# Three of four gather groups of the second pair placed between the first layer tiles, and another order for the last two norms

## What was changed

Of the sixteen indirect transfers of the second pair, which stood on POOL ahead of the layer tiles, four stay there; the other twelve go into the "late" place of steps 0, 1 and 2, four in each. The combine and the statistics of those two sequences move to the "mid" place of the next step, and their norm1 stages and transposes follow half a step to a step later. For the last pair of the last layer the norm stages take earlier places, both transposes come before the first `hidden`, and three `l1_` stages of the last sequences change places.

```diff
     experts(SLOT_TILES + 2 - at[0])
-    for b in second:
-        put("gather", b, 0)
-        put("gather", b, 1)
+
+    put("gather", U, 0)
     for name in ("att_T", "project0"):
         for b in second:
             put(name, b)
@@
     linear(0, 0, 2, "late")
+    for s in range(3):
+        at_step(s, "late", "gather", U + (s + 1) // 2, (s + 1) % 2)
     for b in second:
         u = b - U
-        at_step(u + 1, "late", "combine", b)
-        at_step(u + 1, "late", "norm1_stats", b)
-        at_step(u + 2, "late", "norm1_power", b)
-        at_step(u + 3, "early", "norm1", b)
-        at_step(u + 3, "late", "state_T", b, 0)
+        at_step(u + 2, "mid", "combine", b)
+        at_step(u + 2, "mid", "norm1_stats", b)
+        at_step(u + 3, "early", "norm1_power", b)
+        at_step(u + 3, "late", "norm1", b)
+        at_step(u + 4, "early", "state_T", b, 0)
@@
                 at_step(s + 1, "early", "shift", p * U + u, l)
+                if (l, p) == (L - 1, PAIRS - 1):
+
+                    at_step(s + 1, "early", "norm_stats", p * U + u, l)
+                    at_step(s + 1, "early" if u else "late", "norm_power", p * U + u, l)
+                    at_step(s + 1, "late", "norm_h", p * U + u, l)
+                    if u:
+                        for i in range(U):
+                            at_step(s + 1, "early" if i == 0 else "late", "normed_T", p * U + i, l)
+                    continue
                 at_step(s + 1, "late", "norm_stats", p * U + u, l)
                 at_step(s + 2, "early", "norm_power", p * U + u, l)
                 at_step(s + 2, "mid", "norm_h", p * U + u, l)
@@
                              (s + 2, "early", (("l1_feat", 1),)), (s + 2, "late", (("l1_kv", 0), ("l1_num", 0))),
-                             (s + 3, "early", (("l1_kv", 1),)), (s + 3, "late", (("l1_num", 1), ("l1_oT", 0))),
-                             (s + 4, "early", (("l1_oT", 1),)), (s + 4, "late", (("l1_out", 0),)), (s + 5, "early", (("l1_out", 1),))):
+                             (s + 3, "early", (("l1_kv", 1),)), (s + 3, "late", (("l1_oT", 0),)),
+                             (s + 4, "late", (("l1_out", 0), ("l1_num", 1))), (s + 5, "early", (("l1_oT", 1),)),
+                             (s + 5, "late", (("l1_out", 1),))):
```

## The computation

```python
# B, N, D = 4, 512, 128
xn = layernorm(x)
x = x + linear_attention0(xn) + experts(xn)       # 8 experts, each token uses 2
xn = layernorm(x)
x = x + linear_attention1(xn) + layers(xn)        # 2 layers
# experts: out[token] = sum over its 2 experts of gate * (gelu(h @ W1[e] + b1[e]) @ W2[e] + b2[e] + x)
def layer(x):
    h = shift_token(x)                            # half of the columns come from the token before
    q, k, v = split(h @ wqkv)                     # 8 heads of 64
    q, k = rotary_xpos(l2norm(q) * qs, l2norm(k) * ksc)
    x = x + local_attention(q, k, v) @ wo         # windows of 64 tokens, and the window before
    h = layernorm(shift_token(x)) * lg + lb
    a, g = split(h @ w1 + b1)
    return x + (a * gelu(g)) @ w2 + b2
```

## Baseline

| | before |
|---|---|
| time, median of 3 runs | 693.53 us (692.77 to 694.32) |
| profiled execution: its own time, and its span in the profile | 697.47 us, 695.7 us |
| PE, busy and share of the span | 595.3 us, 86% |
| DVE | 461.4 us, 66% |
| ACT | 380.9 us, 55% |
| POOL | 376.3 us, 54% |
| mean granted TensorE clock | 0.956 |
| chain that ended last: PE, DVE, issue, POOL, ACT | 58%, 16%, 9%, 8%, 7% |

### One profiled run, no edit

The page is one execution under the profiler, slowest core; times in us unless marked ns, Lnnn a source line. Parts: engine busy times, 40 slices in busy tenths (PEclk is TensorE's granted clock), DMA queues, the critical chain, the costliest instruction groups (busy, mean ns, idle before and its releaser), DMA issues.

```text
span 695.7 us, 13707 instructions
## 1 busy us (share of the span) xinstructions
PE 595.3 (86%) x5096; PEld 449.7 (65%) x5096; DVE 461.4 (66%) x930; ACT 380.9 (55%) x690; POOL 376.3 (54%) x248
## 2 busy tenths in 40 slices
PE   3557888986988847669999999999999999998876
PEld 3355778876977724546776766666657667576754
DVE  5876673371597223786898895688965889764263
ACT  4236645368545416336777674766656667646331
POOL 4482235004771285446999784589745898633010
PEclk9978999999999968888999999999999999999999
DMA  9934468576784110000110110100100111001001
GB/s 278 311 111 142 115 187 231 141 198 181 189 252 115 58 49 16 1 15 17 32 33 17 32 29 5 25 19 22 33 16 16 25 24 27 22 13 51 1 1 31
DMA packets 41148, 53.62 MB, mean 77 GB/s; under 512 B 5061, under 2 KB 29434, under 8 KB 41082
## 3 DMA queue, kind: packets, MB, share of 16 engines
q1 hardware_dynamic: 39034, 48.54, 25.0%
q0 software_dynamic: 2048, 4.20, 2.0%
HBM read 36.09 MB, written 9.18 MB: 65 GB/s over the span
## 4 chain that ended last, share of the span: by engine, by line
PE 58%; DVE 16%; issue 9%; POOL 8%; ACT 7%; DMA 2%; SPq 0%; DVEq 0%; POOLq 0%; ACTq 0%
PE ps L1529 10%; PE ps L1706 6%; PE ps L1682 4%; PE ps L1674 4%; PE ps L1746 4%; PE ps L1794 3%; PE ps L1951 3%; PE ps L1938 3%; PE ps L1939 3%; PE ps L1774 3%; PE ps L1624 3%; PE ps L1712 3%; POOL slot_rows L810 2%; POOL arena L821 2%; DVE arena L1126 2%
## 5 line engine op out<-in xcount | busy, mean ns | idle before, releaser
L1529 PE MATMUL ps<-cst,arena 128*128 128x128 f32 x782 | 121.0, 286 | 44.6 <-DVE arena L1213 10.4
L1529 PEld LDWEIGHTS ps<-cst,arena 128*128 128x128 f32 x782 | 92.0, 146 | 74.9 <-issue 33.4
L840 POOL TENSOR_TENSOR rn<-ssq,cst 128x16 f32<-128x16 f32 x32 | 92.8, 2901 | 42.9 <-DVE ssq L1369 41.5
L847 POOL TENSOR_TENSOR arena<-arena,rn 128x1024 f32<-128x1024 f32 x32 | 72.2, 2256 | 44.9 <-DVE arena L1360 42.4
L834 POOL TENSOR_TENSOR arena<-arena,tabs 128x512 f32<-128x512 f32 x64 | 88.2, 1400 | 4.8 <-ACT arena L935 4.8
L800 POOL TENSOR_TENSOR arena<-arena 128x1152 f32<-128x1152 f32 x14 | 30.4, 2194 | 78.9 <-DVE arena L1213 50.6
L1351 DVE TENSOR_TENSOR arena<-arena,tabs 128x1024 f32<-128x1024 f32 x32 | 45.2, 1411 | 32.4 <-ACT arena L935 32.3
L1706 PE MATMUL ps<-wqkv,arena 128*128 128x512 f32 x128 | 62.7, 614 | 3.5 <-ACT arena L923 2.6
L935 ACT ACTIVATE arena<-ps 128x1024 f32<-128x1024 f32 x32 | 32.8, 1025 | 54.8 <-PE ps L1706 54.8
L1005 ACT ACTIVATE arena<-ps,arena 128x128 f32<-128x128 f32 x184 | 52.4, 369 | 13.1 <-PE ps L1674 12.7
L1682 PE MATMUL ps<-arena 128*128 128x128 f32 x368 | 52.9, 290 | 3.2 <-ACT arena L1011 3.1
(11 more groups left out here) (191 smaller groups left out, 1296.9 us busy)
## 6 DMA issues: line engine op xcount, KB each, us to landing
arena<-in_pack SPq DMA_DIRECT2D x46, 515.0 KB, 3.9
arena<-arena SPq DMA_DIRECT2D x56, 130.0 KB, 2.2
slot_rows<-arena SPq DMA_DIRECT2D x2, 1472.0 KB, 11.8
arena<-slot_rows SPq DMA_DIRECT2D x46, 64.0 KB
out_rows<-arena SPq DMA_DIRECT2D x46, 64.0 KB, 3.5
wqkv<-in_L_ffn_wqkv SPq DMA_DIRECT2D x1, 1536.0 KB
x<-in_x SPq DMA_DIRECT2D x4, 256.0 KB, 4.8
out<-x SPq DMA_DIRECT2D x4, 256.0 KB, 2.5
```

Source lines behind the costliest of these rows:

```text
L840: g.tensor_tensor(rn[:, b % 2], ssq[:, b % 2], mhalf, ALU.pow).then_inc(rn_ready, 1)
L847: g.tensor_tensor(qk, qk, bc(rn[:, b % 2], 2, D1), ALU.mult).then_inc(rotated, 1)
L1529: return nc.tensor.transpose(dst, src, ident)
```

## Timing with the edit

The edit cost 1.1% of the run time.

The changed kernel takes 700.71 us (median of 4 runs, 697.75 to 704.10), the kernel before 693.15 us beside it: a ratio of 1.0106, 95% interval 1.0076 to 1.0135. The change makes the kernel 1.1% slower.

The account below looks back on a forecast made before the run. It took POOL to bound the kernel ahead of the layer tiles and the in-order lists in the first layer steps; 8.5 + 5 + 0.5 = 14 us off 693.5 gave 679.5 us, range 674.5 to 687.

Parts of the forecast that it names:

- The gathers' way out of the front: Ahead of the layer tiles: twelve gather instructions (14.9 us) leave POOL's list; only ScalarE's 8.55 us wait counts, 8.5 us won.
- The other batches of gathers: Steps after the first: two later batches delay the inverse norms about 10 us but remove two waits; 5 us gained.
- two POOL waits of 18.1 us: First layer steps: POOL waited 9.19 us for a rotation and 8.92 us for norm1; both were to go.
- VectorE's share: Steps 2 and 3: VectorE's combine, statistics and norm1 hold them near 13 us, losing about 3 of 8 us.
- freeing the last norm from its place behind the first hidden stage: At the end: TensorE's 1.81 us idle ahead of that norm's transposes goes, linear attention stages move in; 0.5 us won.
- The strongest way to be slower: Gather batches delay each tile by 5 us, over 15 us back against 8.5 won: about 701 us; slower had chance 0.05.

## Afterwards

### Why the prediction was wrong

The prediction summed 8.5 us won at the front, 5 us in the following steps and 0.5 us at the end to 14 us faster, 679.5 us; the kernel became 7.6 us slower, 700.71 against 693.15 us. The main cause is not the moved gathers but two other moves of the same change: in the traces step 0 won 7.6 us, and steps 4 to 6 lost 9.9 and the end 5.4. (A step is the time from one tile's query and key projection to the next tile's; PSUM is the memory that TensorE writes its results to, in numbered banks.) The transposes of the second pair's states, now early in steps 4 and 5, hold back the scores, the first matmuls of a tile's attention, through a PSUM bank that both write: with these transposes late in their step and the end as before, the kernel took 686.29 us, 8.2 us less than with them early (694.49 us). And the new order at the end costs 5.4 us in the trace: with the old end alone the changed kernel took 694.49 us.

- *The gathers' way out of the front is worth the wait that they caused on ScalarE, about 8.5 us, not their 14.9 us.* Right, as read from the traces. That wait went from 8.55 us to 1.07 us, and step 0 became 7.6 us shorter (26.3 to 18.7). No run moved the gathers alone; with the two bad moves undone the kernel took 686.29 us, 7 us less than the kernel before beside it (693.38, ratio 0.9907).
- *The other batches of gathers delay the inverse norms by 10 us but remove two POOL waits of 18.1 us, and after VectorE's share 5 us are won in steps 1 to 3.* Wrong. These steps took 44.9 us, and 45.0 before. This is the first failing step: it counted POOL's idle time as time to be won, where POOL was itself waiting for VectorE. One wait fell from 9.19 to 0.54 us and the step did not shorten (17.0 us before, 17.6 after). Before, TensorE waited 5.42 us there for POOL, and POOL for VectorE's combine; after, TensorE waits 6.42 us for VectorE's row of combine, statistics and division, and the combine takes 3.82 us instead of 2.31. That VectorE sets the length there is read from the traces and was not tried by a run. The other wait did not go away (8.92 us before, 9.96 after), and with the early state transposes it did not matter: with the end as before and the memset that waits moved behind the inverse norms it shrank to 1.86 us, and the kernel took 694.45 us, as without that move (694.49).
- *Nothing was counted for the new place of the state transposes.* This is the larger failure, a missing term of 9.9 us in steps 4 to 6 (27.1 to 37.0 us). Put late in the step, the transposes' bank is emptied while the next projections run. Put early, they fill bank 3 just ahead of the scores, and ScalarE reaches the three copies that empty it only after two other stages of its list, so the scores wait 3.30 us in two steps and VectorE waits for the scores. Late transposes took 8.2 of the 9.9 us back (37.0 to 28.8); 6.6 us of that are the two waits, and most of the rest, by estimate 1.4 us, is TensorE's half clock after the second (granted 0.50). The Trainium skill, page "PSUM — Partial Sum Buffer", section "PSUM bank collisions raise a hardware error", gives the rule to guard PSUM with semaphores by bank and quadrant, or more simply by bank, and not by address. This kernel guards it by bank, and the trace agrees: the scores start 0.15 us after the end of the last copy out of bank 3. A place in a step has to be checked against who uses the bank next.
- *At the end, freeing the last norm from its place behind the first hidden stage wins 0.5 us.* Wrong: 5.4 us were lost. The 1.81 us of TensorE's idle time ahead of its transposes went, and from the first hidden stage to its output the kernel is 0.9 us faster (7.7 us, 8.6 before). In exchange, TensorE is idle for 3.73 us at the transposes' new place, and the first hidden stage, which all of the rest follows, waits for that norm's transposes and for an attention output, VectorE's addition and a numerator that pass one after the other through bank 6. It starts 11.8 us after the last output projection instead of 7.6, and a further attention output ahead of the second hidden stage costs another 2.1 us (4.2 + 2.1 - 0.9 = 5.4). With the norms alone in the new order the end is 2.1 us longer, with the attention stages alone 4.0 us, in one trace of each. Moving the row behind the first hidden stage let that stage start after 7.9 us, but the row then delayed its output, and the kernel took 704.38 us.
- *The strongest way to be slower: gathers that delay each tile by 5 us, 701 us.* The number is near by luck; the way was another. With the gathers where the change put them, the kernel was 0.9% faster than before once the other two moves were undone.

What stays open: the 1.7 us by which steps 4 to 6 stay longer with late transposes (28.8 against 27.1 us), what the gathers' move is worth alone, and whether the early state transposes or the new norm places could win with other banks; none of these was tried.

### What to carry to other kernels

When stages are moved in lists that each engine runs in order, check for every moved stage which buffer it fills, who must empty it, and which stage of the old order needs that buffer next: two rows of transposes of 0.6 us each, placed in front of the wrong user of a bank, cost 8.2 us here. The longest wait of an engine in the profile is no gain by itself; ask what on the bounding engine waits for it, here the work behind a wait of 10 us was freed of it, and nothing was won. Change one such placement at a time: one part of this change was worth having, and it was hidden by two that were not.

### What the runs showed of the hardware

With the attention stages moved behind the first hidden stage, TensorE's granted clock fell to half, 1.2 of 2.4 GHz (0.50 over 6.0 us), right after an idle wait of 3.73 us, and matmul pairs of 128x512 took 1.91 us there where they take 1.02 at the full clock. So an extra wait ahead of a busy stretch was paid for a second time. In the changed kernel the first hidden stage met the same (1.91 us), with the granted clock at 0.54 from 666.6 to 673.5 us, while with the old end it was 1.00 in that stretch. Not every such wait did this: in the changed kernel the scores waited 3.30 us twice, and the granted clock was 0.99 after the first (310.0 to 322.6 us) and 0.50 after the second (322.6 to 325.6 us).

VectorE's combine took 3.81 to 3.83 us in all seven traces with the moved gathers, for the first sequence of the second pair; for the other sequence, and for both in the kernel before, it took 2.30 or 2.31 us. In the changed kernel's trace the slow part ran beside POOL's rotation (275.08 to 277.64 us), and the instructions behind it, beside POOL's gathers, took 0.34 to 0.35 us; no run tried the combine without the rotation beside it.
